# Statistics of two batches moved into the inner layers of the first, and one row load issued a chunk sooner

### What is the reference?

```python
def reference(x, ...):
    y = attention(_layernorm(x))          # 16 heads of 16; y = out @ W_unify + b_unify
    x = x + _layernorm(y)                 # statistics of the attended values y
    f = _layernorm(x)
    x_mixed = _mix(f, mix_kernel)         # three neighbouring tokens
    h = einsum(x_mixed, W1) + b1          # nine paths
    scores = tanh(x_mixed @ Wo1 + bo1) @ Wo2 + bo2
    collapsed = (h @ W2 + b2)[argmax(scores)]
    t = layernorm(f + collapsed) * gamma + beta
    return x + _layernorm(t)
```

### Which lines change?

The last of the six pairs of row loads of pair 0, group 0 is issued after the stores of chunk (2, 1) and no longer after those of (3, 0). VectorE computes the statistics of batch 2's attended values after inner step 1 of batch 0 (before: step 7) and those of batch 3 after step 8 of batch 0 (before: step 7 of batch 1). ScalarE scales batch 2's values in steps 4 and 5 of batch 0, and GpSimd adds them to x earlier in its list. Scaling and residual of batch 3 stay in batch 1, behind the statistics that batch 0 made.

```diff
-            fetched = {(1, 0): range(0, 1), (1, 1): range(1, 2), (2, 0): range(2, 4), (2, 1): range(4, 5),
-                       (3, 0): range(5, 6)}
+            fetched = {(1, 0): range(0, 1), (1, 1): range(1, 2), (2, 0): range(2, 4), (2, 1): range(4, 6)}
...
             # gpsimd, sequence
-                if ahead:
-                    inverse_root(ln_y, b + 2, every)
-                if not first:
+                if first:
+                    inverse_root(ln_y, 2, every)
+                    attention_residual(2)
+                    inverse_root(ln_y, 3, every)
+                else:
                     residual(b - 1, 1)
...
                 if ahead:
-                    attention_residual(b + 2)
+                    if not first:
+                        attention_residual(b + 2)
                     inverse_root(ln_r, b + 2, every)
...
             # scalar
-            def scale_attended(b):
+            def scale_attended(b, h):
                 act.wait_ge(ln_y.rstd_ready, b + 1)
-                for t in range(TILES):
+                for t in range(h * HT, (h + 1) * HT):
                     ins = act.activation(projected(b)[:, t, :], projected(b)[:, t, :], ACT.Copy,
                                          scale=ln_y.rstd[:, t:t + 1])
-                    if t % HT == HT - 1:
-                        ins.then_inc(y_scaled, 1)
+                ins.then_inc(y_scaled, 1)
...
                     if k in (2, 3) and not last:
                         features(b + 1, k - 2)
+                    if k in (4, 5) and first:
+                        scale_attended(2, k - 4)
...
                     hidden(b + 1)
-                    if ahead:
-                        scale_attended(b + 2)
+                    if ahead and not first:
+                        for h in range(HALVES):
+                            scale_attended(b + 2, h)
                     layer_norm(b, 0)
...
             # vector, sequence
-                    if ahead and k == 7:
-                        attended_stats(b + 2)
+                    if first and k == 1:
+                        attended_stats(2)
+                    if first and k == 5:
+                        shift_of_attended(2)
+                    if first and k == 8:
+                        attended_stats(3)
...
                 last_stats(b, 0)
-                if ahead:
+                if ahead and not first:
                     shift_of_attended(b + 2)
```

### Where does the old version spend its time?

One profiled execution on the slowest core, in us unless ns is written; L12 is line 12 of the kernel. 1 busy time (PEld: TensorE's weight loads), 2 busy tenths in 40 slices (PEclk: granted clock), 3 DMA queues, 4 the chain that ended last, 5 costly groups with the idle time before them and its releaser, 6 DMA issues.

```text
span 803.2 us, 18098 instructions
## 1 busy us (share of the span) xinstructions
PE 731.0 (91%) x7392; PEld 341.7 (43%) x7392; DVE 310.7 (39%) x731; ACT 630.4 (78%) x807; POOL 137.9 (17%) x152
## 2 busy tenths in 40 slices
PE   3888699999999999999999999999999997989990
PEld 2444233333343333334333343333375745647470
DVE  7699801011101101013051011034153778678577
ACT  3778499999999999999999999999934553573332
POOL 6344410000000000001010000010010234433252
PEclk9999899999999999999999999999999999899995
DMA  5557687258347256246246146140000000001011
GB/s 155 182 171 196 184 159 82 33 69 107 51 43 94 39 57 81 36 47 82 31 52 81 28 55 81 27 56 2 2 1 1 0 2 26 27 0 53 0 53 52
DMA packets 43986, 50.21 MB, mean 63 GB/s; under 512 B 9366, under 2 KB 31327, under 8 KB 43911
## 3 DMA queue, kind: packets, MB, share of 16 engines
q1 hardware_dynamic: 42502, 48.55, 35.2%
q10 hardware_dynamic: 1408, 0.57, 0.3%
HBM read 31.93 MB, written 17.17 MB: 61 GB/s over the span
## 4 chain that ended last, share of the span: by engine, by line
PE 73%; DVE 11%; ACT 6%; issue 5%; POOL 2%; DMA 1%; SPq 0%; ACTq 0%; DVEq 0%; POOLq 0%
PE psum L1466 27%; PE psum L1447 25%; PE psum L1602 4%; PE psum L1373 3%; PE psum L1575 3%; ACT region L707 3%; DVE region L1111 2%; PE psum L1548 2%; PE psum L1482 2%; PE psum L1385 2%; DVE ln_v_stats L856 1%; PE psum L1360 1%; PE psum L1525 1%; PE psum L1555 1%; ACT vall L686 1%
## 5 line engine op out<-in xcount | busy, mean ns | idle before, releaser
L707 ACT ACTIVATE region<-psum 128x1024 f32<-128x1024 f32 x512 | 471.8, 1116 | 15.9 <-PE psum L1447 15.8
L1447 PE MATMUL psum<-region 99*32 99x512 bf16 x4096 | 273.4, 381 | 5.2 <-DMA region<-qk_parts 3.4
L1466 PE MATMUL psum<-region 128*32 128x512 f32 x2048 | 271.7, 597 | 2.3 <-ACT region L707 1.2
L1447 PEld LDWEIGHTS psum<-region 99*32 99x32 bf16 x4096 | 119.7, 96 | 211.8 <-issue 146.3
L1020 DVE STREAM_TRANSPOSE region<-psum 128x512 f32<-128x512 f32 x32 | 22.9, 717 | 394.4 <-PE psum L1466 394.3
L1466 PEld LDWEIGHTS psum<-region 128*32 128x32 f32 x2048 | 56.3, 109 | 82.8 <-ACT region L707 52.0
L531 POOL COPY region<-vall 128x512 f32<-128x512 f32 x16 | 11.8, 741 | 387.5 <-PE psum L1466 387.5
L1602 PE MATMUL psum<-w,vall 128*128 128x256 f32 x320 | 70.9, 380 | 0.0
L1575 PE MATMUL psum<-region,w 128*128 128x512 f32 x128 | 61.5, 603 | 5.0 <-DVE vall L1146 5.0
L1602 PEld LDWEIGHTS psum<-w,vall 128*128 128x128 f32 x320 | 60.6, 190 | 10.6 <-issue 2.4
L1373 PE MATMUL psum<-region,wdown 128*128 128x512 f32 x64 | 31.7, 641 | 13.3 <-ACT vall L686 12.6
(11 more groups left out here) (160 smaller groups left out, 636.9 us busy)
## 6 DMA issues: line engine op xcount, KB each, us to landing
region<-qk_parts SPq DMA_DIRECT2D x192, 128.0 KB
qk_parts<-comb SPq DMA_DIRECT2D x48, 256.0 KB, 3.0
xall<-in_L_attn_x SPq DMA_DIRECT2D x8, 512.0 KB, 3.9
out<-region SPq DMA_DIRECT2D x6, 512.0 KB, 3.0
out<-region SPq DMA_DIRECT2D x4, 256.0 KB, 2.2
w<-in_L_ffn_W SPq DMA_DIRECT2D x1, 512.0 KB
w<-in_L_ffn_W SPq DMA_DIRECT2D x2, 256.0 KB
shift_parts<-zeros SPq DMA_DIRECT2D x1, 384.0 KB, 2.4
```

What stands on the lines that cost most here:

```text
L707: act.activation(probs[:, s % PROBS, :], bank(2 * SLOT[s], 2), ACT.Exp, scale=SCALE).then_inc(exp_done, 1)
L1447: ins = pe.matmul(bank(2 * SLOT[s] + c)[strip:strip + 32, :], krows[g][0:ROWS, j, kt * P + strip:kt * P + strip + 32], qrows[g][0:ROWS, j, ...
L1466: ins = pe.matmul(bank(6 + c)[j * 32:(j + 1) * 32, :], vst[g][:, kt, j, :], probs[:, (m * JH + j) % PROBS, c * CHUNK:(c + 1) * CHUNK], sta ...
```

### How long did it take before?

| what | value |
| --- | --- |
| time, median of 3 runs | 804.39 us (803.64 to 804.42) |
| the profiled execution: its own time, its span | 805.32 us, 803.2 us |
| busy share of the span: PE, ACT, DVE, POOL | 91%, 78%, 39%, 17% |
| chain that ended last, by engine | PE 73%, DVE 11%, ACT 6%, issue 5%, POOL 2%, DMA 1% |
| granted clock of TensorE, mean; 668 to 683 us; 683 to 695 us | 0.981; 0.93; 0.80 |
| the same, 718 to 732 us; 732 to 747 us | 1.00; 1.00 |
| ScalarE, scaling of batch 2's attended values, L772 x8, at 638.77 us | 3.29 us |
| GpSimd, batch 2's attention residual, L580 x2, at 640.53 us | 4.66 us |
| VectorE, mix of batch 2 (L1111 x4), at 675.70 us | 7.08 us |

### What was predicted before the run?

The prediction took the attention stage as a chain without slack and VectorE's order as setting the late stage's end. Load, batch 1 and batch 0 summed: 804.4 - 1.3 - 4.5 + 3.0 = 801.6 us, between 799.8 and 804.0.

### Faster or slower?

New time over old: 0.9962, so close to no change.

Over twelve runs of each, the changed kernel takes 802.47 us (median; 800.17 to 804.10) and the kernel before 805.33 us (803.29 to 808.31). The ratio is 0.9962, with a 95% interval from 0.9949 to 0.9976: faster by 0.38%, about 3.1 us; the two medians differ by 2.9 us. The profiled execution took 804.1 us, the longest of the twelve; its span is 801.9 us. Against the 803.2 us of the profile before that is only 1.3 us, less than the medians say; why is part of what follows.

A forecast was written before the change was run, and what follows sets the result against it.

The forecast's parts named there:

- Batch 1: Late stage, batch 1: without the statistics ahead of the mix it should look like batch 2, minus 4.5 us.
- Batch 0: Late stage, batch 0: second set delays the mix, projection starts 2.3 to 3.5 us later, say 3.0.
- the product of step 8: Batch 0: hidden product 8 ready near 626.7 us, as now, since the first set largely replaces the old one.
- Two of ScalarE's masks: Batch 0: ScalarE waits for its root and scales rows between mask copies, making hidden products 2 and 3's 3 to 4 us late.
- The load: End of projections: last row load issued a chunk earlier, first score near 95.7 us instead of 97.00, about 1.3 us kept.
- What the sum left out: batch 2: Late stage, batch 2: 46.96 us from routing to routing, used as batch 1's model; no term of its own.
- The strongest way to slower: Batch 0: masks held longer, gap lowers TensorE's clock, loss grows to 7 us, 805.6 us total; slower given 0.09.

### Why was the prediction right, and where it was off?

A batch's round is counted here from its routing matmuls on TensorE to those of the next batch. In each round VectorE mixes the rows of the next batch, and the projection, eight matmul records behind the mix, leads to the next routing. The change makes the kernel 0.38% faster because the statistics of batch 3's attended values no longer stand ahead of the mix in batch 1, where VectorE's order and TensorE's clock set the time. Batch 1's round falls from 51.50 to 46.81 us; batch 0 takes 2.54 us more for the work that came to it; the early load takes 0.96 us off the start of the attention stage. With batch 3's set alone put back into batch 1, its round took 50.79 us and the kernel 806.24, a ratio to before of 0.9997 (0.9984 to 1.0010), and the gain is gone.

The prediction was 801.6 us from 804.4, a saving of 2.8 us (0.35%); measured was 0.38%. Point by point:

**Batch 1, forecast -4.5 us, measured -4.69.** The step was that batch 1 would look like batch 2, which carries no such set. It does: 46.81 us beside 46.96 in the profile before. The saving has two parts in the traces. TensorE's wait for the mix fell from 4.27 to 1.99 us: 2.28, less than the set's 3.7, as VectorE now waits 1.35 us for a hidden product that had been ready before. The other part, 2.41, is the projection behind that wait, 6.11 us before and 3.70 after; behind the same wait it took 5.40 with the load alone moved and with batch 3's set put back, so there this part was 1.70. That this part is the clock was shown on its own: with four matmuls without use put into the wait and VectorE's order untouched, the kernel before took 803.17 us, a ratio of 0.9975 (0.9962 to 0.9989), with a granted clock of 1.00 where it had been 0.50. That 0.50 is the level of 1.2 GHz, against 2.4 at 1.00, and TensorE had stood still for 4.27 us ahead of it. The Trainium skill, "TensorE: Matmul & The Clock Gate", Part 1, has throttling as the default state that activity releases, with these two levels; the trace agrees, with 0.50 behind the wait and 1.00 again from 690 us on, and 0.98, 0.88 and 0.75 in other slices are read as mixtures of the two.

**Batch 0, forecast +2.3 to +3.5 and 3.0 in the sum, measured +2.54.** The step was that the second set of statistics, batch 3's, delays the mix and TensorE runs out of outer products. It did: the projection waited 1.22 us, and took 3.70 us where it had taken 3.43. The rest, 1.05 us, came from the first set, batch 2's: it holds the product of an inner step, so that TensorE waits 0.78 us for it. With only this set moved (batch 3's put back) batch 0 was 1.05 us longer. The prediction named this delay, but had it made good by the product of step 8. That product did come no later; TensorE's list did. Its last hidden product began at 623.53 us, before at 623.29, though the stage had begun 0.80 earlier: 1.04 us late, and the outer products with it. So the total fell into the range by another split than forecast: the second set added 1.49 us (43.92 against 42.43), less than the 2.3 that the range began with, and the first set, counted as nothing, the other 1.05. Two of ScalarE's masks came 2.9 and 3.5 us later, about as forecast, and ended no wait of TensorE.

**The load, forecast -1.3 us, measured -0.96.** The wait moved from the load to VectorE's rests (what is left of the values once their bf16 part is taken off), as forecast, but the first score started at 96.04 us and not near 95.7: this term was too large. With the load alone moved the wait was 2.48 us instead of 3.37, and the time 0.17% lower (interval 0.03% to 0.31%). How much of the 0.96 us the attention stage keeps one pair of traces can't show: from the first score to the first routing the eight traces took between 502.8 and 503.7 us, and the two compared here 503.38 and 503.54.

**What the sum left out: batch 2.** The prediction took batch 2 as unchanged. In the profile of the changed kernel it is 1.70 us longer, since its projection took 5.40 us and not 3.70, at a granted clock of 0.68 to 0.75 behind a wait of 1.99 us. Without it the two profiles would differ by 3.0 us and not by 1.3, close to the 2.9 of the medians; the profiled execution was 1.6 us above the median of its kernel. The changed kernel with two matmuls without use in this wait had 46.95 us there, so no moved work made it longer. Whether the change makes this loss more frequent is open. Of the seven traces without matmuls in this wait, the three with batch 2's set in its new place show the loss and the four others don't, at the same wait of 1.98 to 1.99 us. Three traces against four are too few to tell a cause from chance, and no run settles it.

**The strongest way to slower**, that batch 0's wait lowers the clock there and the loss grows to 7 us, did not happen: the granted clock was 1.00 from 603 to 650 us, with waits of 0.78 and 1.22 us.

That the total came so close is in part luck: the load's term was too large by 0.34 us and batch 0's cost by 0.46, which partly cancel, and batch 2's loss was not in the sum at all.

### What carries over to other kernels?

Work on a shared engine is cheapest where the engine that sets the end still has work of its own: the same 3.7 us of statistics cost 4.0 to 4.7 us in a batch with a full VectorE (50.79 or 51.50 us with them, 46.81 without) and 1.5 (43.92 against 42.43 us) in one where TensorE still had outer products to run. The earlier set that the change moved along with it cost 1.05 us; whether the later one could move without it, no run shows. When a wait of the matmul engine is shortened, look at the matmuls behind it too, as half of the gain can be there; whether it is the clock is seen by filling the wait with matmuls that nobody reads and that end before it does. Before two profiles are compared by their spans, split them at the same landmark in every round, since one lowered clock in one round moved the span here by more than half of the effect.

### What did the runs show of the hardware?

A wait of 4.27 or 4.28 us in TensorE was followed by a lowered clock in all three traces that have it, at a price of 1.7 or 2.4 us in the eight records of the projection. A wait of 1.98 or 1.99 us was followed by it in some executions: in the nine cases in batches 1 and 2 the projection took 5.40 us three times and 3.70 six times. Behind the waits of 0.84 and 0.27 us that remained where the gap was filled it took 3.70.

Some of VectorE's operations on two operands of the working memory (SBUF) stretched here while GpSimd added rows. The shift of batch 2's attended values, 0.16 us before, took 1.22 us inside GpSimd's residual in the changed kernel's timelines of the two engines:

```profile
618.75 4.68 POOL L579 TENSOR_TENSOR xall<-xall,comb 128x1024 f32<-128x1024 f32 x2 [1.81 <-ACT comb L774]
```

```profile
619.91 1.22 DVE L1086 SCALAR_TENSOR_TENSOR shift_y<-ln_y_mean,ln_y_rstd 128x8 f32<-128x8 f32 x1
```

The shift ends at 621.13 us, about where the first of GpSimd's two operations does (618.75 and half of 4.68). It cost nothing here, since the next product still waited 0.18 us for its mask. The mix takes 4.99 us in batch 0 and 7.09 in batch 1 of the same kernel, where GpSimd adds a residual beside it. In batch 0 a root on GpSimd (128x8, 1.65 us from 629.97) reaches into the mix without lengthening it, so not every operation of GpSimd does this. The Trainium skill, "SBUF — State Buffer", section "SBUF: two separate sides", describes an exclusive lock between a GpSimd operation that reads SBUF and a VectorE operation with two inputs from SBUF; the stretched rows, 1.22 for 0.16 us and 7.09 for 4.99, agree, the root beside the mix does not show it, and no run here took GpSimd's work away to show it by itself.
